# Writing out the loop over pairs of heads in a one-core attention stage, for all engines

### Which function is being tuned?

```python
x = x + 0.5 * ffn(layernorm(x))
x = x + attn(layernorm(x))
x = x + 0.5 * ffn(layernorm(x))

# attn: q, k of 64 columns a head, v and g of 128, s of 64 slots
s = clip(h @ Ws, -32, 32); z = cumlogsumexp(s, time)
g_t = exp(z[t-1] - z[t]);  p_t = exp(s - z)
hk = hk * g_t + k_t (x) p_t;   ok_t = (q_t * scale) . hk
pv = softmax(ok)
hv = hv * g_t + p_t (x) v_t;   o_t = pv_t . hv
o = o * rsqrt(mean(o^2) + EPS) * g_norm_weight * silu(h @ Wg)
out = o @ Wo
```

### What was edited?

For each of the five engines the hardware loop over pairs 0 to 6 becomes a Python loop over the same bodies. The body is then in the program seven times instead of once, its waits compare with constants, and no engine branches back. SyncE's loads take a fixed address instead of one from a register. Order, operands and number of the arithmetic instructions stay as they were.

```diff
@@ sync
-                sp.dma_start(stage[:, 0:width], watt[bass.ds(pair, 1), :, col:col + width].rearrange("a p n -> (a p) n")).then_inc(piece_loaded, 16)
-            with sp.Fori(0, PAIRS - 1) as i:
+                sp.dma_start(stage[:, 0:width], watt[pair, :, col:col + width]).then_inc(piece_loaded, 16)
+            for i in range(PAIRS - 1):
                 load(i, 0, i, 4)
@@ gpsimd
-            with pool.Fori(0, PAIRS - 1) as i:
-                pair(i, False)
-            pair(PAIRS - 1, True)
+            for i in range(PAIRS):
+                pair(i, i == PAIRS - 1)
@@ scalar
-            with act.Fori(0, PAIRS - 1) as i:
-                pair(i, False)
-            pair(PAIRS - 1, True)
+            for i in range(PAIRS):
+                pair(i, i == PAIRS - 1)
@@ vector
-            with dve.Fori(0, PAIRS - 1) as i:
-                pair(i, False)
-            pair(PAIRS - 1, True)
+            for i in range(PAIRS):
+                pair(i, i == PAIRS - 1)
@@ tensor
-            with pe.Fori(0, PAIRS - 1) as i:
-                pair(i, False)
-            pair(PAIRS - 1, True)
+            for i in range(PAIRS):
+                pair(i, i == PAIRS - 1)
```

### What did one profiled run look like?

How to read it: one execution, slowest core, us unless ns; L and a number is a source line. 1 busy time by engine, 2 the same in 40 slices (tenths; PEclk the granted TensorE clock), 3 DMA queues, 4 the chain that set the end, 5 groups by cost and what they waited for, 6 DMA issues and landing times. The chain is left out here.

```text
span 2167.5 us, 30602 instructions
## 1 busy us (share of the span) xinstructions
PE 2022.1 (93%) x11728; PEld 1662.0 (77%) x11728; DVE 1399.8 (65%) x2607; ACT 669.2 (31%) x1156; POOL 281.6 (13%) x242
## 2 busy tenths in 40 slices
PE   2999999959999999999999999999998598999996
PEld 2788888857887878878878878878887387888885
DVE  5675666767666665666666666666677565666657
ACT  3444444534121222212221221212222143444443
POOL 3100001031020020110110110201202103000003
PEclk9999999989999999999999999999999699999998
DMA  5342333530010010000100100100001234342337
GB/s 213 136 146 95 129 107 131 165 117 8 1 37 9 8 31 8 18 28 1 37 9 1 37 9 1 37 8 15 23 1 39 95 111 112 122 136 97 120 127 229
DMA packets 46911, 149.22 MB, mean 69 GB/s; under 512 B 5824, under 2 KB 5824, under 8 KB 46784
## 3 DMA queue, kind: packets, MB, share of 16 engines
q1 hardware_dynamic: 38544, 121.13, 17.3%
q0 software_dynamic: 8240, 26.24, 3.6%
HBM read 125.31 MB, written 22.04 MB: 68 GB/s over the span
## 5 line engine op out<-in xcount | busy, mean ns | idle before, releaser
L1245 PE MATMUL at_pj<-at_w_lo,at_xT_hi 128*128 128x512 f32 x512 | 210.2, 410 | 0.0
L1245 PE MATMUL at_pj<-at_w_hi,at_xT_hi 128*128 128x512 f32 x512 | 200.8, 392 | 0.0
L1245 PE MATMUL at_pj<-at_w_hi,at_xT_lo 128*128 128x512 f32 x512 | 200.7, 392 | 0.0
L1219 PE MATMUL at_pj<-at_xT_hi,at_w_lo 128*128 128x512 f32 x384 | 158.9, 414 | 13.0 <-issue 12.2
L580 DVE TENSOR_TENSOR last_ff_w_lo<-last_ff_stage,last_ff_w_hi 128x1024 fp32r<-128x1024 f32 x80 | 98.0, 1225 | 96.5 <-ACT last_ff_w_hi L413 96.5
L580 DVE TENSOR_TENSOR first_ff_w_lo<-first_ff_stage,first_ff_w_hi 128x1024 fp32r<-128x1024 f32 x80 | 98.0, 1225 | 90.6 <-ACT first_ff_w_hi L413 90.5
L1219 PE MATMUL at_pj<-at_xT_hi,at_w_hi 128*128 128x512 f32 x384 | 152.2, 396 | 0.0
L1219 PE MATMUL at_pj<-at_xT_lo,at_w_hi 128*128 128x512 f32 x384 | 152.1, 396 | 0.0
L862 POOL TENSOR_TENSOR at_coef<-at_ms,minus_half 128x4 f32<-128x4 f32 x64 | 63.5, 1009 | 558.1 <-DVE at_ms L1177 558.1
L677 PE MATMUL last_ff_ps_h<-last_ff_xT_hi,last_ff_w_lo 128*128 128x512 f32 (+1 forms) x320 | 120.2, 376 | 13.7 <-issue 12.0
L838 POOL TENSOR_TENSOR at_w_lo<-at_stage,at_w_hi 128x1024 fp32r<-128x1024 f32 (+1 forms) x36 | 78.5, 2181 | 397.7 <-ACT at_w_hi L902 397.7
(11 more groups left out here) (307 smaller groups left out, 4770.2 us busy)
## 6 DMA issues: line engine op xcount, KB each, us to landing
first_ff_stage<-wff SPq DMA_DIRECT2D x80, 512.0 KB, 3.5
last_ff_stage<-wff SPq DMA_DIRECT2D x80, 512.0 KB
at_stage<-watt SPq DMA_DIRECT2D x24, 512.0 KB, 3.6
at_stage<-watt SPq DMA_DIRECT2D x16, 384.0 KB, 3.2
xres<-x SPq DMA_DIRECT2D x4, 1024.0 KB, 10.0
first_ff_xg<-sorted_rows SPq DMA_DIRECT2D x4, 1024.0 KB, 6.3
slot_rows<-first_ff_y POOLq DMA_DIRECT2D x4, 1024.0 KB, 6.7
last_ff_xg<-sorted_rows SPq DMA_DIRECT2D x4, 1024.0 KB, 6.2
```

The lines of the kernel that those rows point to most:

```text
L1219: last = pe.matmul(PJ[(7 * k + part) % 2][:, :], wq(w, kk, part), x[:, kk, tok], start=(kk == 0 and n == 0), stop=(kk == KC - 1 and n == 2))
L1245: last = pe.matmul(PJ[(7 * k + 3 + t) % 2][:, :], x[:, kk, tok], wvg(w, kk), start=(kk == 0 and n == 0), stop=(kk == KC - 1 and n == 2))
```

### How fast was the old version?

| what | value |
|---|---|
| time, median of 3 runs | 2157.71 us (2156.02 to 2160.22) |
| profiled execution | 2169.04 us, span 2167.5 us |
| mean granted clock of TensorE | 0.979 |
| PE busy | 2022.1 us, 93% of the span |
| DVE busy | 1399.8 us, 65% |
| ACT busy | 669.2 us, 31% |
| POOL busy | 281.6 us, 13% |
| instruction fetch, queue q8 | 100 packets, 1.64 MB |
| instruction fetch, queue q14 | 27 packets, 0.22 MB |
| instructions executed | 30602 |

### What did the forecast say?

TensorE was taken to bound the attention loop, busy about 147.6 of 150 us per pair. 2157.7 - 16.3 = 2141.4 us if the clock dip goes too, 2143 if it stays; predicted 2142 us, range 2138 to 2149.

### Faster or slower?

The edit saved 0.69% of the run time.

| | before | written out |
|---|---|---|
| median | 2158.97 us (4 runs, 2156.02 to 2161.59) | 2145.05 us (4 runs, 2141.80 to 2146.75) |
| ratio, 95% interval | | 0.9931 [0.9913, 0.9949] |
| profiled execution, its span | 2169.04, 2167.5 us | 2141.80, 2140.2 us |
| the seven pairs, by the traces | 1049.96 us | 1034.61 us |

The kernel is 0.7% faster, by 13.9 us between the medians; the seven pairs that were looped are 15.35 us shorter. The two spans differ by more, 27.3 us, and the rest isn't the change's. 3.4 us of it lie ahead of the first pair. Behind the seven pairs, where the programs are the same, the trace of before is 8.5 us longer (608.3 against 599.8 us). It has three issue gaps there, in the last feed-forward, that the other lacks. The run profiled there was itself 7 us above the slowest of the four timed ones.

The account below looks back on a forecast made before the run.

Parts of the forecast that it names:

- That the gaps behind TensorE's six branches are the price, and go with the branches: Attention loop, first matmul behind each branch back: six issue gaps, 12.2 us together, vanish once the branches are removed.
- The size, 16.3 us for six boundaries: Seven looped attention pairs: 1049.96 us less seven times pair 0's 147.67 us gives 16.3 us to gain.
- That the other engines' loops and the register arithmetic in waits give nothing: VectorE, ScalarE and GpSimd branches and register arithmetic in waits lie beside a busy TensorE: no gain of their own.
- Whether the dip of the clock goes with the gap: First unit behind the first boundary: clock dip to 0.96, some 1.5 us; 2141.4 us if it goes, 2143 if it stays.
- The other side, that written-out code is fetched late in every unit: All 28 units: fetches 0.7 us late would eat the 16.3 us, giving about 2161 us; given little, slower 0.04.

### Why was the prediction right?

The cause of the gain is TensorE's branch back, and in it the fetch of its target. In the loop each of six taken branches held up TensorE's sequencer for 3.57 to 3.79 us; TensorE had less than 2 us of matmuls in hand and then stood still for about 2 us, 12.2 us in all. With TensorE's loop alone written out the kernel took 2141.60 us against 2161.05 (ratio 0.9924); with all other engines written out and TensorE's loop put back it took 2160.08 (0.9998). With every loop and branch kept, and only the target of TensorE's branch announced to its fetch at the top of each pass, the branch fell to 0.35 us and the time to 2145.41 us (0.9938). A loop of two passes over a single wait, put at the same six places of the written-out kernel, cost nothing that can be seen (2143.21 us). The Trainium skill has this rule (Runtime: NRT & Kernel Launch, section Instruction fetch mechanics): a taken branch whose target lies outside the fetched window has to wait for its page. The far and near branches here agree with that: 3.6 us over a whole pair, 0.2 us over two instructions. The section also puts the window at two pages, of 256 instructions each. TensorE's branch in the feed-forward goes back over some 800 instructions and took 0.24 us, so that size doesn't fit TensorE here, and the measurement decides: the window reached further back.

- **That the gaps behind TensorE's six branches are the price, and go with the branches,** held. They were 12.2 us and are gone. The difference of 15.35 us over the seven pairs splits as follows. The gaps are 12.2 us. Each boundary costs a little more than its gap: at the first, from the start of the last matmul before the gap to the start of the second behind it, it is 2.66 us where it would be 0.46, so 2.20 us are lost, though the trace gives the gap as 1.94; 0.26 us six times are 1.6 us. The clock dip is about 1.5 us, as the unit with it took 40.65 us and the five like it 39.15 to 39.31. Together that is 15.3 us.
- **The size, 16.3 us for six boundaries**, was 0.95 us too high, because the base was a little too short. It took pair 0, 147.67 us, as what every pair would take. Written out, pair 0 takes 147.67 us and the later ones 147.80 to 147.86: six times 0.15 us are the 0.9. Nearly all of it is in the first unit, 36.79 us against 36.92: the windows are cut at a reciprocal of VectorE, and that of pair 0 opens one matmul later in TensorE's order than the others, so that one projection matmul fewer falls into it. The measured 2145.05 us lies 3 us above the 2142 forecast, within the range of 2138 to 2149. About 1 us of that is this term and 1.3 us that the kernel before stands at 2158.97 us over four runs instead of 2157.71 over three; the rest is within what runs of one kernel differ by (2141.80 to 2146.75).
- **That the other engines' loops and the register arithmetic in waits give nothing** held, by the two runs that split the change by engine. Their own branches took 0.04 to 0.08 us even with a loop.
- **Whether the dip of the clock goes with the gap** was left open, and in the seven pairs it did. There it shows behind one of six gaps before and behind two of six with TensorE's loop put back (0.96 in the unit concerned, some 1.5 us each; in the kernel before, TensorE stood still for 1.94 us and the mean was then 0.73 over that unit's first 5 us and 1.00 again from its third 5 us on); in the traces of the four kernels without gaps the first unit of each of pairs 1 to 6 took 36.9 us, with no dip. But such a gap isn't needed for one: in the last pair, which has no branch, units ran at 0.96 in the kernel with the hint (40.7 and 40.8 us) and in the one with the short loops (40.8 us), behind waits of at most 1.5 us, and at 1.00 in others. What sets it off was not settled.
- **The other side, that written-out code is fetched late in every unit** (about 2161 us), didn't happen: all 28 units took 36.8 to 37.05 us. One argument against it was wrong in part, as far as the totals tell. The prediction read the 1.64 MB of fetched instructions as a sign that looped code is fetched anew in every pass. For TensorE that fits: with its loop written out queue q8 of the instruction fetch moved less, 86 packets (1.41 MB) instead of 100, and with the loop and the hint 95, which reads as if the loop even fetched code that it then dropped. It doesn't fit the rest: queue q14 rose from 27 to 40 packets wherever the other engines were written out, whether TensorE's loop was there or not, which reads as if some of their looped code had stayed on hand. The packets aren't marked by engine, so both are readings of the totals.

### What carries over to other kernels?

Look at what ends the idle time at a loop's first instruction. If it says "issue", compare the branch's own event with that of a short loop: here 3.6 against 0.2 us. Here the cost fell on the engine whose body is long and which is the bottleneck, once for each pass, so write out (or give a fetch hint to) that engine's loop and leave the others. Here the hint, with the body in the program once, gave the same gain within the intervals (ratio 0.9938 against 0.9931). For the price of a boundary, take start to start across it, and not the gap alone, and take as base a pass in steady state rather than the first.

### What was not expected of the hardware?

- One hint instruction of 36 ns per pass took a taken branch from 3.66 to 0.35 us, while its target stayed some 2000 instructions back.
- The two loops of TensorE had very different branches, 0.24 us at about 400 matmuls with their weight loads, and 3.6 us at 980; the limit between them was not looked for.
- After a gap of some 2 us the granted clock sometimes dipped (0.96 over the unit behind it, 3 of 12 gaps), for some 1.5 us more. In the last pair it also did so in some traces behind waits of at most 1.5 us.
